# A graph attention kernel: seven of ten tiles with the row added by DMA, and the source scores' rows spread by TensorE

### What does this kernel compute?

```python
def gat_layer(x, W, a_src, a_dst, bias, src, dst, heads, out_c, concat):
    n = x.shape[0]
    h = (x @ W).reshape(n, heads, out_c)
    al_s = jnp.einsum('nhc,hc->nh', h, a_src)
    al_d = jnp.einsum('nhc,hc->nh', h, a_dst)
    e = jax.nn.leaky_relu(al_s[src] + al_d[dst], NEG_SLOPE)
    m = jax.ops.segment_max(e, dst, num_segments=n)
    ex = jnp.exp(e - m[dst])
    z = jax.ops.segment_sum(ex, dst, num_segments=n)
    alpha = ex / (z[dst] + 1e-16)
    msg = h[src] * alpha[:, :, None]
    out = jax.ops.segment_sum(msg, dst, num_segments=n)
    out = out.reshape(n, heads * out_c) if concat else out.mean(axis=1)
    return out + bias
# block: x = layernorm(x + gat_layer(elu(gat_layer(x, 8 heads of 96)), 1 head of 768))
# block: x = layernorm(x + gat_layer(elu(gat_layer(x, 4 heads of 512)), 1 head of 768))
```

### What was edited?

The summed tiles become 0, 1, 2, 3, 7, 8, 9 (in the last head 6, 7, 8, 9 instead of 7, 8, 9), with four slots instead of three; the fourth slot is the first quarter of the ring, and the taken tiles use the second quarter and 1250 spare columns of hreg, 25 behind each head's 97. For that, TensorE's weights for the aggregation are 97 columns wide instead of 128, and the fill with ones covers one column per head instead of 32. The source scores of a head no longer go to DRAM and come back: TensorE spreads them over the partitions by a product with the identity, in three pieces beside tiles 6, 7 and 8 of the head before the one that takes their maxima, and ScalarE copies each piece out of PSUM, behind exponentials 7, 8 and 9. ScalarE's order is otherwise the same, with the second set of Relus moved behind exponential 4.

```diff
@@ -154,7 +154,11 @@
         b2_b = p_lin[:, 2 * F:3 * F]
         as_0 = wf[:, 2 * F:2 * F + N]
         ad_b = wf[:, 0:N]
-        r_slot = [pool_buf[:, at:at + N] for at in range(2 * F + N, 2 * F + 4 * N, N)]
+        r_slot = [pool_buf[:, at:at + N] for at in range(2 * F + N, 2 * F + 4 * N, N)] + [ring[:, 0, :]]
+        R = len(r_slot)
+        s_slot = [(hreg[:, :].rearrange("p (r c) -> p r c", c=128)[0:P, 0:50, CA + 1:CA + 26],
+                   lambda ap: ap.rearrange("p (r c) -> p r c", c=25)),
+                  (ring[0:P, 1, :], lambda ap: ap)]
         as_b = ring[:, 2, :]
         as_z = zb
 
...
@@ -349,9 +355,10 @@
 
             return g - (g >= G0) - (g >= G1) - (g >= G2)
 
-        SUMMED = [[0, 1, 2, 7, 8, 9]] * (HA - 1) + [[7, 8, 9]]
+        SUMMED = [[0, 1, 2, 3, 7, 8, 9]] * (HA - 1) + [[6, 7, 8, 9]]
+        SUM_OF = [(g, t) for g in range(HA) for t in SUMMED[g]]
         TAKEN = [[t for t in range(T) if t not in tiles] for tiles in SUMMED]
-        TAKEN_AT = [{0: (3,), 2: (4,), 4: (5,), 5: (6,)}] * (HA - 1) + [{0: (0, 1), 1: (2,), 2: (3,), 3: (4,), 4: (5,), 5: (6,)}]
+        TAKEN_AT = [{0: (4,), 2: (5,), 5: (6,)}] * (HA - 1) + [{0: (0, 1), 1: (2,), 2: (3,), 3: (4,), 4: (5,)}]
 
         def subs(g):
 
...
@@ -493,7 +500,7 @@
                 pool.wait_ge(*(spread_used_v, spreads(0, 6) // 2) if g == 0 else (m_stored, 16 * rows(g)))
                 for n in range(relus(g), relus(g + 1)):
                     pool.wait_ge(relu_done, n + 1)
-                    pool.dma_start(r_slot[n % 3][0:P], p_rows[g, 1].partition_broadcast(P) if g else p_b[0:P, 1, :], accum_op=ALU.add).then_inc(add_done[n % 3], 16)
+                    pool.dma_start(r_slot[n % R][0:P], p_rows[g, 1].partition_broadcast(P) if g else p_b[0:P, 1, :], accum_op=ALU.add).then_inc(add_done[n % R], 16)
 
             arows(1, arow, as2_0.rearrange("h c -> (h c)"), ad2_0.rearrange("h c -> (h c)"), (arow_used, 1))
             jobs_stored(pool)
@@ -567,7 +574,7 @@
                 sp.wait_ge(alt_used, nth + 1)
                 sp.dma_start(as_rows[g:g + n].rearrange("h (t p) -> (h t) p", p=P),
                              row_out[0:n * T, 0, :]).then_inc(row_stored, 16)
-                sp.wait_ge(row_stored, 16 * (nth + 1))
+                sp.wait_ge(row_stored, 16 * nth)
 
             def load_ad(g):
 
@@ -578,11 +585,9 @@
                 sp.dma_start(ad_b[:, :], ad_rows[g].partition_broadcast(128)).then_inc(ad_in, 16)
 
             def load_as(g):
-                if g >= 2:
-                    sp.wait_ge(m_done, g)
-                if g > G0:
-                    sp.wait_ge(lo_done, 10 * HL[g])
-                sp.dma_start(as_0[:, :] if g < HA else as_b, as_rows[g].partition_broadcast(128)).then_inc(asb_in, 16)
+                sp.wait_ge(m_done, g)
+                sp.wait_ge(lo_done, 10 * HL[g])
+                sp.dma_start(as_b, as_rows[g].partition_broadcast(128)).then_inc(asb_in, 16)
 
             def row_of_m(g, before_load=None):
                 sp.wait_ge(mt_used, rows(g))
@@ -660,19 +665,13 @@
                 load_job(m)
             for b in range(T):
                 job_io(BATCH[b])
-            store_rows(0, HA, 0)
+            sp.wait_ge(alt_used, 1)
             sp.dma_start(ad_rows.rearrange("h (t p) -> (h t) p", p=P), row_out[0:HA * T, 1, :]).then_inc(ad_stored, 16)
-            load_as(1)
             load_ad(0)
-
-            def load_scores(g):
-                if g + 1 < HA:
-                    load_as(g + 1)
-                load_ad(g)
 
             for g in range(HA + 1):
                 if g + 1 < HA:
-                    row_of_m(g + 1, lambda: load_scores(g + 1))
+                    row_of_m(g + 1, lambda: load_ad(g + 1))
                 if g == HA:
                     sp.wait_ge(a_used, T * HA)
                     load_v_row(0)
@@ -870,6 +869,18 @@
                 if 4 <= t < 7:
                     spread_z(n, t - 4)
 
+            def spread_as(g, q, bank):
+
+                if g >= 2:
+                    pe.wait_ge(zb_done, 3 * (g - 2))
+                    pe.wait_ge(as_taken, 3 * (g - 1) + q)
+                c, w = PIECES[q]
+                for t in range(c // P, (c + w) // P):
+                    last = nc.tensor.matmul(PS[:, bank, t * P - c:(t + 1) * P - c],
+                                            al_src[0:P, g, t:t + 1].to_broadcast([P, 128]), ident[0:P, 0:P],
+                                            start=True, stop=True)
+                last.then_inc(as_spread, 1)
+
             def aggregate_0(g):
 
                 bank = 3 * (g % 2)
@@ -878,9 +889,11 @@
                 for t in range(T):
                     if g == HA - 1:
                         z_step(g - 1, t)
+                    if g + 2 < HA and 6 <= t < 9:
+                        spread_as(g + 2, t - 6, 6)
                     pe.wait_ge(mul_done, g * T + t + 1)
                     for q, (c, w) in pieces():
-                        last = nc.tensor.matmul(PS[:, bank + q, 0:w], h0[0:P, t, g, :], a32[0:P, t, c:c + w],
+                        last = nc.tensor.matmul(PS[0:CA + 1, bank + q, 0:w], h0[0:P, t, g, 0:CA + 1], a32[0:P, t, c:c + w],
                                                 start=t == 0, stop=t == T - 1)
                     last.then_inc(a_used, 1)
 
@@ -907,6 +920,8 @@
 
                 if q == 0:
                     pe.wait_ge(zr_done, n + 1)
+                    if n < HA:
+                        pe.wait_ge(as_taken, 3 * min(n + 2, HA - 1))
                 if 3 * n + q >= 1:
                     pe.wait_ge(zb_done, 3 * n + q)
                 c, w = PIECES[q]
@@ -919,8 +934,11 @@
             pe.wait_ge(al_done, 1)
             spread_row(al_src[0:P, 0, :], (0, 1, 2), PIECES)
             turn_both_scores(HA, 7)
+            for q in range(3):
+                spread_as(1, q, 3 + q)
             pe.wait_ge(m_done, 1)
             pe.wait_ge(spread_used, spreads(0, 3))
+            pe.wait_ge(as_taken, 3)
             spread_row(pcol[0:P, 0, :], (3, 4, 5), PIECES)
             spread_row(pcol[0:P, 1, :], (0, 1, 2), PIECES)
             pe.wait_ge(spread_used_v, spreads(0, 6) // 2)
@@ -1215,8 +1233,8 @@
 
             def scores_out(n, nth, bank):
                 act.wait_ge(alt_done, nth + 1)
-                if nth >= 1:
-                    act.wait_ge(row_stored, 16 * nth)
+                if nth >= 2:
+                    act.wait_ge(row_stored, 16 * (nth - 1))
                 nc.scalar.activation(row_out[0:n * T, 0, :], PS[0:n * T, bank, 0:P], ACT.Copy).then_inc(alt_used, 1)
 
             def m_out(g, bank=7):
@@ -1318,6 +1336,17 @@
             act.wait_ge(alt_done, 1)
             nc.scalar.activation(row_out[0:HA * T, :, :].rearrange("p a n -> p (a n)"), PS[0:HA * T, 7, 0:2 * P],
                                  ACT.Copy).then_inc(alt_used, 1)
+
+            def as_out(g, q, bank):
+
+                act.wait_ge(as_spread, 3 * (g - 1) + q + 1)
+                if g >= 2:
+                    act.wait_ge(m_done, g)
+                c, w = PIECES[q]
+                nc.scalar.activation(as_0[0:P, c:c + w], PS[0:P, bank, 0:w], ACT.Copy).then_inc(as_taken, 1)
+
+            for q in range(3):
+                as_out(1, q, 3 + q)
             row_out_of(0, 3, p_b[:, 0, :], PIECES, (3, 4, 5))
             def weights_of_head(g):
 
...
@@ -1360,19 +1388,26 @@
                         z_out(g - 1, CA, [t])
                 m_out(g + 1)
                 exp(3)
-                relu(3)
+                exp(4)
                 relu(4)
-                exp(4)
                 relu(5)
+                exp(5)
+                relu(6)
                 if g >= 1:
                     elu_exp(g - 1, CA, g - 1, 2)
                     elu_relu(g - 1, CA, g - 1, 2)
-                for t in range(5, 8):
+                for t in range(6, 8):
                     exp(t)
+                if g + 2 < HA:
+                    as_out(g + 2, 0, 6)
                 if g >= 1:
                     elu_high(g - 1, CA, 2)
                 exp(8)
+                if g + 2 < HA:
+                    as_out(g + 2, 1, 6)
                 exp(9)
+                if g + 2 < HA:
+                    as_out(g + 2, 2, 6)
 
             def last_steps(g, t):
                 if t == 0:
@@ -1567,7 +1602,7 @@
             def scores_0(t):
                 if t == 0:
                     dve.wait_ge(arow_in, 32)
-                nc.vector.memset(h0[:, t, :, CA:128], 1.0)
+                nc.vector.memset(h0[:, t, :, CA:CA + 1], 1.0)
                 dve.wait_ge(lin_used_a, t + 1)
                 for i in range(2):
                     link(nc.vector.tensor_tensor(prod[0:P, i, :].rearrange("p (h c) -> p h c", c=CA),
@@ -1637,8 +1672,10 @@
                 else:
                     if g in (0, G1):
                         dve.wait_ge(spread_used, spreads(g, 3))
+                    elif g < HA:
+                        dve.wait_ge(as_taken, 3 * g)
                     else:
```

(34 more changed lines are left out.)

### Where does the old version spend its time?

One profiled execution on the slowest core, in us unless ns is written; L12 is line 12 of the kernel. 1 busy time (PEld: TensorE's weight loads), 2 busy tenths in 40 slices (PEclk: granted clock), 3 DMA queues, 4 the chain that ended last, 5 costly groups with the idle time before them and its releaser, 6 DMA issues.

```text
span 1672.4 us, 21239 instructions
## 1 busy us (share of the span) xinstructions
PE 1421.2 (85%) x7734; PEld 976.1 (58%) x7734; DVE 1165.8 (70%) x1764; ACT 621.6 (37%) x772; POOL 123.8 (7%) x199
## 2 busy tenths in 40 slices
PE   5889972787877889699999988899897899998897
PEld 3567662444444468578767544455453458886686
DVE  7788858899999748797347466866767531115974
ACT  3245433577666621161114334534535330000510
POOL 6000000111111100000001000100000010000010
PEclk9999995887888979789899999999998999999899
DMA  3135404788887835114333328267255272110042
GB/s 100 39 111 182 157 2 91 153 171 174 166 177 158 177 97 166 56 29 133 99 103 95 92 75 131 91 113 113 88 87 78 58 175 103 65 44 22 1 120 74
DMA packets 104222, 174.06 MB, mean 104 GB/s; under 512 B 55057, under 2 KB 72265, under 8 KB 101640
## 3 DMA queue, kind: packets, MB, share of 16 engines
q1 hardware_dynamic: 86952, 86.33, 22.3%
q0 software_dynamic: 17184, 86.55, 21.2%
HBM read 130.60 MB, written 38.50 MB: 101 GB/s over the span
## 4 chain that ended last, share of the span: by engine, by line
PE 52%; DVE 23%; DMA 10%; issue 7%; ACT 6%; DVEq 1%; POOL 1%; ACTq 0%; SPq 0%; POOLq 0%
PE PS L775 15%; PE PS L985 10%; PE PS L1070 8%; PE PS L778 7%; DVE ring L1625 5%; PE PS L816 4%; DMA pool_buf<-p_rows 4%; DVE ring L1685 3%; DVE areg L1760 3%; DVE ring L1675 3%; DMA h1s<-hl_out 3%; PE PS L854 2%; DMA pool_buf<-p_b 2%; PE PS L883 2%; DVE areg L1691 1%
## 5 line engine op out<-in xcount | busy, mean ns | idle before, releaser
L1070 PE MATMUL PS<-areg,hreg 125*128 125x375 f16 (+1 forms) x1440 | 270.0, 346 | 13.6 <-DVE pool_buf L1712 9.3
L985 PE MATMUL PS<-hreg,areg 125*125 125x385 f16 (+1 forms) x1200 | 209.8, 335 | 14.3 <-ACT areg L1244 13.0
L1070 PEld LDWEIGHTS PS<-areg,hreg 125*128 125x128 f16 x1440 | 140.6, 99 | 136.3 <-issue 13.4
L883 PE MATMUL PS<-areg,hreg 125*128 125x375 f32 (+1 forms) x480 | 192.1, 558 | 24.7 <-DVE areg L1760 24.6
L985 PEld LDWEIGHTS PS<-hreg,areg 125*125 125x125 f16 x1200 | 166.4, 140 | 56.3 <-issue 13.3
L883 PEld LDWEIGHTS PS<-areg,hreg 125*128 125x128 f32 x480 | 95.7, 206 | 116.8 <-issue 62.4
L1813 DVE CUSTOM_DVE_ANT_0 pool_buf<-PS,pool_buf 125x768 bf16<-125x768 f32 x40 | 36.7, 955 | 134.4 <-ACT hreg L1398 116.8
L775 PE MATMUL PS<-pool_buf 128*125 128x512 f16 x360 | 116.0, 392 | 16.0 <-DVE hreg L1888 15.3
L816 PE MATMUL PS<-areg 128*125 x528 | 109.2, 349 | 17.6 <-issue 10.2
L1237 ACT ACTIVATE ring<-ring,al_low 125x1250 f32<-125x1250 f32 x60 | 80.3, 1338 | 104.4 <-DVE ring L1675 104.1
L1549 DVE TENSOR_SCALAR areg<-areg,p_b 128x1250 f16 x176 | 96.1, 589 | 26.6 <-PE PS L816 17.4
(11 more groups left out here) (204 smaller groups left out, 2260.1 us busy)
## 6 DMA issues: line engine op xcount, KB each, us to landing
pool_buf<-p_rows POOLq DMA_DIRECT2D x39, 610.4 KB, 11.0
pool_buf<-x1t POOLq DMA_DIRECT2D x38, 375.0 KB, 3.4
p_b<-p_rows SPq DMA_DIRECT2D x10, 1250.0 KB, 6.4
hreg<-in_L_gnn_W SPq DMA_DIRECT2D x48, 256.0 KB, 4.9
h1s<-hl_out SPq DMA_DIRECT2D x28, 312.5 KB, 7.7
ring<-h1s POOLq DMA_DIRECT2D x10, 875.0 KB, 4.7
pool_buf<-in_L_gnn_W SPq DMA_DIRECT2D x32, 192.0 KB, 6.0
w2b_s<-pool_buf SPq DMA_DIRECT2D x32, 192.0 KB, 6.7
```

The costliest lines, as they stand in the source:

```text
L883: last = nc.tensor.matmul(PS[:, bank + q, 0:w], h0[0:P, t, g, :], a32[0:P, t, c:c + w], start=t == 0, stop=t == T - 1)
L985: last = nc.tensor.matmul(PS[0:P, b + i, 0:w], ahl[0:P, la, t, d * P:(d + 1) * P], hl2[0:P, lh, t, c:c + w], start=begin and la + lh == 0, ...
L1070: last = nc.tensor.matmul(PS[:, bank + q, 0:w], lhs, ahl[0:P, l, t, c:c + w], start=t == 0 and i == 0, stop=t == T - 1 and i == len(terms) ...
```

### How long did it take before?

| | before |
|---|---|
| median of 3 runs | 1688.58 us (1687.0 to 1690.87) |
| the profiled execution | 1674.38 us, span 1672.4 us |
| first layer's heads | about 262 to 600 us of the span |
| one head, from its first maximum to the next head's | 470.58 to 510.58 us |
| 471 to 511 us: PE, DVE, ACT busy | 30.48, 39.00, 27.27 us |
| 471 to 511 us: granted clock, DMA share, GB/s | 0.83, 0.82, 171 |

### Did it help?

The edit cost 1.2% of the run time.

| | before | after |
|---|---|---|
| median | 1687.79 us (1683.29 to 1690.87, 4 runs) | 1707.57 us (1703.92 to 1709.72, 4 runs) |
| ratio | | 1.012, 95% interval 1.0097 to 1.0144 |
| the profiled execution | 1674.38 us, span 1672.4 us | 1708.91 us, span 1707.0 us |
| first addition of head 1 to that of head 7 | 313.95 to 550.41: 236.5 us, 39.4 a head | 315.08 to 570.73: 255.7 us, 42.6 a head |
| first addition of head 0 to the first load for the second layer | 271.65 to 585.97: 314.3 us | 270.22 to 610.25: 340.0 us |

The change made the kernel slower by 1.2%, 20 us. The heads' stretch is 25.7 us longer. The profiled execution of the kernel before was 13 us faster than its median, and the rest of the span behind the heads, where both kernels do the same work, lasts 1082 to 1097 us in the eight traces of this study.

The account below looks back on a forecast made before the run. The prediction took the loop of ScalarE and additions, not VectorE, to bound the steady heads: 5 us longer over six heads, less 2 us for the last head's subtraction and part of the fill, 3 us slower: 1692 us, between 1677 and 1704.

Parts of the forecast that it names:

- VectorE alone would need about 38 us a head: First block's heads: VectorE loses a 1.52 us subtraction a head and most of a fill, leaving about 38 us.
- The last addition of the second wave is issued about 2 us later: Steady heads: a later first wave and one more exponential hold the second wave's last addition about 2 us.
- The 3.1 us between landings: First wave: additions land 3.1 us apart, so the fourth lands near 491 instead of 487.8 us.
- The load that goes gives back roughly 2 to 3 us of queueing: Just ahead of the second wave: removing the source scores' load, issued at 490.05 us, returns roughly 2 to 3 us.
- 0 to 1.5 us longer, 0.8 as an estimate: Net lengthening of each steady head by the loop through the additions; over six heads 5 us.
- 0.5 to 1 us for ScalarE's copies: Between the last exponential and the next head's first tile: three new copies out of PSUM add 0.5 to 1 us.
- gain nothing: Heads limited by VectorE at 39.2 us were claimed to become no shorter.
- the last head: Last head: one subtraction fewer, which with part of the fill saves 2 us.

### Why was the prediction wrong?

The forecast was 1692 us, slower by 0.2%, within 1677 to 1704 us. The kernel took 1707.57 us, slower by 1.2%. The direction was right, and so was the mechanism in most of the heads: a loop through the additions that does not shrink. But its sum was wrong in two terms, the delay of the second wave (too small) and the time that the removed load gives back (too large), and it left out a wait for TensorE.

**The main cause.** Head by head, ScalarE and the accumulating DMAs form a loop: exponential of tile 9, the next head's first Relus, the first wave of additions, the Relus of the second wave, the second wave, exponential of tile 9 again. In the kernel before it took 40.0 us a head, hardly more than VectorE, which was busy for 39.0 of 40 us. The seventh summed tile put a fourth addition into the first wave, and ScalarE, which takes its operations in order, stood with the exponential of tile 3 behind that landing before it wrote the tiles of the second wave. The loop became 43.4 us, and VectorE waited. With the seven tiles alone, scores still read by DMA, the kernel was at 1.0109 of the time before, nearly the 1.012 of the whole change. With the changed kernel's Relus of the second wave merely moved ahead of that exponential (the first two of them; the third right behind it), the ratio fell to 1.0055; with that order and without the spread it was 0.997, at 38.1 us a head. So the seven tiles do save what VectorE loses in work, once nothing holds the second wave.

**"VectorE alone would need about 38 us a head."** Right: 37.4 us busy in a head of 38.0 us, where the other loop had been shortened.

**"The last addition of the second wave is issued about 2 us later."** This term was too small. Counted from the start of the exponential of tile 9, that addition was issued after 28.29 us in the kernel before and after 32.21 us in the changed one. The delay is 3.9 us, or 3.5 us without ScalarE's copy of 0.46 us, which the prediction counts apart: 1.2 us for the fourth Relu before the first wave, 2.78 us for the fourth addition, and 0.52 us less between the waves. The 3.1 us between landings was a fair price for the fourth addition; what this term left out is that the fourth Relu stands on ScalarE ahead of the wave as well.

**"The load that goes gives back roughly 2 to 3 us of queueing."** This is the step that failed most. The second wave's part of the loop became only 0.48 us shorter (11.71 to 11.23 us). The load had lain in a gap. The DMA engines' busy share in 40 slices, first of the kernel before, 471 to 511 us (slices of 1.0 us), then of the kernel after, 527.65 to 570.73 us (1.08 us):

```profile
DMA  8999999999999963000097299989999999940389
```

```profile
DMA  6999999999999999982000006799899999992099
```

Before, the engines stand still between the waves, from 487 to 491 us, then carry the scores (the 9 and the 7), and the second wave begins as that ends. After, the whole gap is empty. A line of the trace on the load in the kernel before, time from issue to landing, shows that it met no queue:

```profile
DMA to landing us min/median/max: 3.5/3.8/4.1
```

The other row loaded in each head, the destination scores, has the same size, is issued beside the additions and lands after 9.2 us at the least, 9.7 us in the median. The Trainium skill, page "DMA: Bandwidth & Descriptors", section "SWDGE vs HWDGE vs iDMA", says that GpSimd's and SyncE's transfers feed different internal queues of the same engines, which take turns. The trace agrees: 3.8 us for such a row alone and 9.7 us beside the additions.

**"0 to 1.5 us longer, 0.8 as an estimate."** The prediction's own terms, 2 us later, 2 to 3 us back and 0.5 to 1 us of copies, add up to a head between 0.5 us shorter and 1 us longer, about 0.3 us longer in the middle. The measured terms, 3.46 + 0.46 - 0.48, make 3.4 us.

**"0.5 to 1 us for ScalarE's copies."** Roughly right as long as the additions set the pace: in heads 3 to 6 the whole change took 0.6 us a head more than the seven tiles alone. But the mechanism had a second half that the prediction did not see. The pieces are spread by TensorE beside tiles 6 to 8, and the last is needed by the next head's maxima. In the kernel before, TensorE ended 2.5 us into the next head's maxima, which did not wait for it; now they do. With the spread alone and six tiles the kernel was at 1.0039, where each of heads 1 to 5, which have spread pieces, took 41.0 us or more and head 6, which has none, 37.2. With the seven tiles and the Relus first it was the same: 41.0 us or more, and 36.5 in head 6. Moving the pieces to tiles 3 to 5 brought the steady heads from 40.3 to 39.4 us and the ratio from 1.0055 to 1.0006.

TensorE comes late to its last pieces in part because it starts the head's aggregation at the lower clock. In the kernel with the Relus first its granted clock was 0.50, the lower of the two levels (1.2 GHz), from 484.2 to 496.5 us, where it was busy for 7.9 of 12.3 us, then 0.55 until 500 us, and 1.00 from there to the end of the head at 518.4 us, where it was busy without a gap. The 36 multiplications of the first six tiles took 15.54 us from 494.15 us on, across that change; six of them took 2.10 us at the end of the head, so the lower clock cost about 2.9 us, an estimate from these two rows. The Trainium skill, page "TensorE: Matmul & The Clock Gate", section "What's actually happening", says that the lower level is the resting state and that activity lifts it; the trace agrees.

**The heads that VectorE limited "gain nothing", and the last head.** The prediction gave 0.8 us to each of six steady heads, 5 us. They took 19.2 us more in all (236.5 to 255.7). Of these, 12.9 us fall in heads 3 to 6, where the loop through the additions sets the pace, and 6.3 us in heads 1 and 2, which took 42.0 and 41.0 us. With the spread alone these two took 41.9 and 41.0 us, with the seven tiles alone 39.0 and 40.6, and the changed kernel's chain of waits runs through TensorE there: so they were lengthened mainly by the wait for the spread pieces. Head 0 took 2.6 us more, and the last head, forecast to be shorter by a subtraction, 4.0 us more. In its aggregation the row of 18 multiplications took 9.43 us at a granted clock of 0.69 (585 to 595 us), where before it took 6.50 us at 1.00 (564 to 571 us). In a run of the changed kernel whose additions to tile 3 in the other heads covered only 25 of 125 partitions, the last head took 36.0 us, 0.4 us more than before, and the same row 6.48 us, though nothing in that head was changed. So most of the 4 us goes with the clock and is not a fixed price of the four summed tiles.

### What carries over to other kernels?

Where an engine looks saturated, work out the period of every other loop through the stage too: here a second one of 40.0 us stood behind VectorE's 39.0 us of work, and moving work into it lengthened the head. Before an operation in an in-order queue waits for a late transfer, put the instructions that start the next transfers ahead of it; that order alone was worth more than 1% with seven tiles. Before a transfer is taken away for the time it gives back, look whether it lies beside others that the kernel waits for: this one lay in a gap and gave back 0.5 us a head. A producer that is placed at the end of one stage for the start of the next can become part of the chain, as TensorE's spread did here.

### What did the runs show of the hardware?

Operations on a tile in strips of 25 columns, 128 apart, cost VectorE and ScalarE next to nothing: the subtraction took 1519 ns into the strips and 1515 ns into a plain tile, the exponential in place 1337 and 1330 ns, and the multiplication that reads them 1452 and 1456 ns. In the kernel with seven tiles, scores read by DMA and the Relus first, the seven additions of a head ran at a DMA share of 0.95 over the whole head. The first three of its first wave landed 3.20 and 2.93 us apart, and the third of the four landed 14.07 us after its issue, where the third of three took 14.66 us in the kernel before. Fewer weight columns, 97 instead of 128, took TensorE's mean weight load from 206 to 181 ns but not its multiplications, 558 and 566 ns.
